# Context and key weights by halves of channels, products of zeros in PE's first waits, paired 64-row low terms, and new orders in a two-layer gated cross-attention kernel

## The chip, the cores and the metric

One Trainium2 chip, all 8 of its cores. The batch of 32 sequences is cut into 8 shares of 4, and every core computes its share alone; the cores don't exchange anything. The time is that of the slowest core, in device microseconds. Each core has TensorE (PE), VectorE (DVE), ScalarE (ACT), GpSimd (POOL) and SyncE (SP), which here issues all loads and stores.

## The reference

Two layers; each adds a gated cross-attention and a gated feed-forward part to `x` (32 x 112 x 256), with one context `ctx_768` (32 x 375 x 192). Everything is in float32.

```python
x = x + tanh(g_xattn[0]) * L0_xattn(layernorm(x), ctx_768, Wq, Wk, Wv, Wo, bo)     # 4 heads of 64
x = x + tanh(g_ffn[0])   * L0_ffn(layernorm(x), W, b, lora...)                     # W + low rank weight
x = x + tanh(g_xattn[1]) * L1_xattn(layernorm(x), ctx_768, Wq, bq, Wk, bk, Wv, bv)  # 1 head of 256
x = x + tanh(g_ffn[1])   * L1_ffn(layernorm(x), W_qkv, W_gate, W_experts, ...)     # 16 heads of 16, and 2 of 8 experts
```

What the change touches is in the first attention: `kp = kv @ Wk.T` and `vp = kv @ Wv.T`, with 192 channels of context on the contracted side and 256 on the other.

## The kernel before, in words

Nothing loops on the chip: every engine has a list of steps, written out by hand in the order in which it works them off, and semaphores between the engines (a `Chain` counts the steps that have been done on a buffer). A step has the number of the sequence in its brackets, 0 to 3: `project_k(2)`, `rows_T(n, b)` for the n-th layer norm of sequence b, `scores0(g, b)` for half g of the heads. So the four sequences go through the same steps, shifted against each other.

Float32 products are made of float16 ones. A factor is scaled and cut into a high and a low half (`_hi` by ACT or POOL, `_lo` = scaled value less high half by DVE), and PE adds high x high, low x high and high x low in float32. For keys and values the 192 channels of context stand as 128 + 64 on the partitions, with the last 64 stored twice, so that one product over 128 rows takes high and low of the context at once: `kvA[b][:, 2]` holds the context's high halves on rows 0 to 63 and its low halves on rows 64 to 127, and `kvs` the high halves on rows 64 to 127. `kv_terms` (five terms) gives the products of one output block: `project_k(b)` runs them for two blocks of 375 columns, `project_v(b)` for three chunks of 125 rows and 256 columns.

PE begins with `warm_up`, 13 products of zeros, 512 columns each (L399). A layer norm goes through DVE (`row_stats`), POOL (`rstd`: three small operations, L1490, L1493, L1496), ACT (`normalise`, L875) and PE (`rows_T`, two transposes through products with the identity, L465), then ACT (`xT_hi`) and DVE (`xT_lo`) cut it for the next product. A softmax of the first attention goes through `scores0`, DVE's `max0`, `max0_T`, ACT's `max0_copy`, `scores0_T`, ACT's `exp0` and `probs0_hi`, POOL's `probs0_lo`, and `values0`. The step `project_v(0)` is the first product with the value weights; on PE's rows it is the group `quad<-linw_hi,kvA` of 256 columns that follows `lora_2` (L407).

POOL also makes the weights ready for the second layer: `less_wex(j)`, `less_wqk` and the like subtract the last row of a weight from all others in two operations (L1520, L1521), and `gate_...` multiply by a gate. In the last part ACT weighs the experts' outputs (`weigh_experts`, L971), POOL adds them to `xres` (`add_experts`, L1575), then the attention (`add_attention`, L1580), and SP stores.

PSUM has 8 banks: one for each sequence (`path_ps`) and four that steps share (`quad`). The table `TURNS` names who holds which of these one after the other, and `take` lets PE wait until the holder before is done.

The order of everything is thus set by five lists and by `TURNS`. The functions that the diff touches, with the profile's line numbers:

## Time and profile before

| | us |
|---|---|
| median of 3 runs (133.9 to 134.71) | 134.01 |
| profiled execution | 135.72 |
| its span on the slowest core, core 7 | 133.9 |
| spans of the eight cores | 130.2 to 133.9 |

The profiled execution's time holds what lies around the span as well. All rows of the profile are of core 7, if nothing else is said, and its times count from the start of that core's span. Of PE, a row in order of time has the start of the first product, the time to the modelled end of the last, and `x` how many; since products overlap, how fast they follow one another is read from the starts. In brackets is the idle time ahead of it and who ended it.

### The profile page before, as it was taken

Reading aid. Unit: us, or ns where it says so; the run is one execution under the profiler, and the core shown is the slowest. Engines: PE = TensorE matmul, PEld = TensorE weight load, DVE = VectorE, ACT = ScalarE, POOL = GpSimd, SP = SyncE. Lnnn points to the kernel's source line nnn. Section 1 sums busy time; section 2 is a strip of 40 time slices with the busy share of each in tenths; the row PEclk is TensorE's granted clock in tenths of the full one; section 3 lists DMA queues with packets and bytes.
Section 4 is the critical chain, followed back from the end, with each engine's and each line's share of the span. In section 5 each row is a group of like instructions: output and inputs, shape, how many; then the busy total and the mean of one; then the engine's idle time right before and its main releaser. Section 6 shows DMA issues by size and latency. Waiting matters only on the chain.

```text
span 133.9 us, 3914 instructions; the slowest of 8 cores (130.2 to 133.9 us)
## 1 busy us (share of the span) xinstructions
PE 120.5 (90%) x1485; PEld 90.7 (68%) x1485; DVE 95.6 (71%) x217; ACT 87.1 (65%) x185; POOL 90.9 (68%) x139
## 2 busy tenths in 40 slices
PE   6937998999998999799997999998999999999960
PEld 2213566877786779687986888886866866768750
DVE  0064879985788666389876989889966978596830
ACT  3045696597555879475277767568588988498820
POOL 8745558258998799887372760966065389789592
PEclk9995599999999999999999999999999999999998
DMA  3988999408500066200430036100000000001111
GB/s 83 170 238 275 278 295 317 147 2 206 149 2 5 2 175 191 104 5 0 130 110 0 0 89 206 60 7 0 0 0 0 7 2 0 5 0 39 34 32 42
DMA packets 6398, 11.41 MB, mean 85 GB/s; under 512 B 992, under 2 KB 2424, under 8 KB 6380
## 3 DMA queue, kind: packets, MB, share of 16 engines
q1 hardware_dynamic: 6380, 11.16, 29.1%
q8 instruction: 12, 0.20, 0.6%
q14 instruction: 6, 0.05, 0.1%
HBM read 10.70 MB, written 0.46 MB: 83 GB/s over the span
## 4 chain that ended last, share of the span: by engine, by line
PE 59%; DVE 9%; POOL 8%; ACT 8%; DMA 6%; issue 6%; SPq 2%; POOLq 1%; ACTq 0%; DVEq 0%
PE path_ps L382 23%; PE quad L382 20%; DMA ctf<-in_ctx_T 6%; PE quad L636 4%; PE quad L444 4%; DVE mx L1217 4%; POOL ln_rs L1493 2%; PE quad L617 2%; PE path_ps L465 2%; POOL p_lo L1504 2%; POOL ln_sh L1496 1%; ACT xn L875 1%; PE quad L512 1%; PE quad L641 1%; DVE ln_st L1189 1%
## 5 line engine op out<-in xcount | busy, mean ns | idle before, releaser
L1575 POOL TENSOR_TENSOR xres<-xres,lin 112x256 f32<-112x256 f32 x32 | 27.0, 845 | 8.5 <-ACT lin L971 7.0
L971 ACT ACTIVATE lin<-quad,cgS 112x256 f32<-112x256 f32 x32 | 13.4, 473 | 5.8 <-PE quad L382 5.7
L1504 POOL TENSOR_TENSOR p_lo<-pT,p_hi 125x896 f16<-125x896 f32 (+1 forms) x8 | 11.6, 1461 | 4.2 <-ACT p_hi L903 4.2
L875 ACT ACTIVATE xn<-xres,ln_sh,ln_rs 112x255 f32<-112x255 f32 (+1 forms) x16 | 9.6, 598 | 6.2 <-POOL ln_sh L1496 6.0
L382 PE MATMUL quad<-wexs_hi,xT_hi 128*112 128x512 f16 x32 | 12.4, 387 | 0.0
L382 PE MATMUL quad<-wexs_hi,xT_lo 128*112 128x512 f16 x32 | 12.1, 379 | 0.0
L382 PE MATMUL quad<-wexs_lo,xT_hi 128*112 128x512 f16 x32 | 12.1, 379 | 0.0
L1299 DVE TENSOR_REDUCE mx<-quad 112x8 f32<-112x896 f32 x8 | 8.6, 1087 | 3.4 <-PE quad L617 3.3
L1493 POOL TENSOR_TENSOR ln_rs<-ln_ve,cst 112x1 f32<-112x1 f32 x16 | 9.3, 579 | 2.4
L1307 DVE TENSOR_TENSOR p_lo<-pT,p_hi 112x896 f16<-112x896 f32 x8 | 9.9, 1245 | 1.3 <-ACT p_hi L960 1.3
L1490 POOL TENSOR_SCALAR ln_ve<-ln_mv 112x1 f32<-112x1 f32 x16 | 4.7, 291 | 8.7 <-DVE ln_mv L1192 7.9
L465 PE MATMUL path_ps<-cst,xn 112*128 112x112 f32 x32 | 6.5, 285 | 2.7 <-ACT xn L875 2.7
L444 PE MATMUL quad<-kvA,linw_hi 128*128 128x375 f16 x24 | 6.7, 390 | 2.3 <-POOL kvA L1568 2.2
L1182 DVE SCALAR_TENSOR_TENSOR xT_lo<-path_ps,xT_hi 128x224 f16<-128x224 f32 x16 | 6.1, 383 | 3.6 <-ACT xT_hi L857 3.6
L1217 DVE TENSOR_REDUCE mx<-quad 112x2 f32<-112x750 f32 x8 | 7.5, 937 | 1.3 <-PE quad L485 1.1
L1520 POOL TENSOR_TENSOR wex<-wex,last_ex 128x512 f32<-128x512 f32 x4 | 5.1, 1269 | 4.4 <-DMA last_ex<-in_last_rows 4.4
L1135 DVE SCALAR_TENSOR_TENSOR linw_lo<-lin,linw_hi 128x512 f16<-128x512 f32 x5 | 3.5, 700 | 6.2 <-ACT linw_hi L818 6.2
L952 ACT ACTIVATE pT<-quad 112x896 f32<-112x896 f32 x8 | 7.4, 924 | 0.7 <-PE quad L641 0.5
L960 ACT ACTIVATE p_hi<-pT 112x896 f16<-112x896 f32 x8 | 7.5, 954 | 0.4 <-PE path_ps L382 0.4
L893 ACT ACTIVATE pT<-quad 125x896 f32<-125x896 f32 (+1 forms) x8 | 5.8, 727 | 2.9 <-PE quad L512 2.7
L1496 POOL TENSOR_SCALAR ln_sh<-ln_mv,ln_rs 112x1 f32<-112x1 f32 x16 | 5.5, 347 | 2.7 <-POOL ln_rs L1493 2.7
L636 PE MATMUL quad<-early 32*112 32x224 f16 x96 | 7.1, 262 | 0.0
(210 smaller groups left out, 448.6 us busy)
## 6 DMA issues: line engine op xcount, KB each, us to landing
wex<-in_w_exp SPq DMA_DIRECT2D x4, 512.0 KB, 6.2
...
```

What stands on the lines that cost most here:

```text
L382: last = mm(o, w, m, start=(n == 0), stop=(n == len(terms) - 1))
L444: end = mm(o[:, m, 0:LK], *terms[m][n], start=(n == 0), stop=(n == 4))
L465: end = pe.transpose(bank(b)[:, c * LQ:(c + 1) * LQ], xn[b][:, c * P:(c + 1) * P], ident[0:LQ, 0:LQ])
L636: mm(o_half[0:LQ, n, c * 2 * LQ:(c + 1) * 2 * LQ], (k2_hi, k2_hi, k2_lo)[t][b][r, c, :], (q2_hi, q2_lo, q2_hi)[t][b][r, c].rearrange("p s ...
L875: act.activation(xn[b][:, 0:w], xres[:, b, 0:w], ACT.Identity, bias=ln_sh[b][:], scale=ln_rs[b][:])\
L971: act.activation(part[:, e, :], shared("EFHI"[j], b)[0:LQ, 0, n * D:(n + 1) * D], ACT.Identity, scale=cgS[b][:, e:e + 1]).then_inc(weighed ...
L1217: dve.tensor_reduce(mx0[b][:].rearrange("p (r j) -> p r j", r=2)[:, :, g], shared("ab"[g], b)[0:LQ, :, 0:LK], AX.X, ALU.max).then_inc(sh0[ ...
L1299: dve.tensor_reduce(mx2[b][:].rearrange("p (n w) -> p n w", n=4)[:, 2 * g:2 * g + 2, 0:4], shared("st"[g], b)[0:LQ, :, 0:4 * LQ].rearrange ...
L1307: tt(p2(p_lo, b)[:, 2 * g:2 * g + 2, :, 0:LQ].rearrange("p n i q -> p (n i) q"), p2T(b)[:, 2 * g:2 * g + 2].rearrange("p n i q -> p (n i) q"),
L1493: pool.tensor_tensor(ln_rs[b][:], ln_ve[b][:], minus_half, ALU.pow).then_inc(path.sem(b), 1)
L1504: pool.tensor_tensor(p0(p_lo, b)[:, :, cs, :, 0:LQ].rearrange("p r c j q -> p r (c j) q"), p0T(b)[:, :, cs].rearrange("p r c (j q) -> p r ...
L1575: pool.tensor_tensor(xres[:, b], xres[:, b], part[:, e, :], ALU.add).then_inc(added.sem(b), 1)
```

## The change

1. The context and the key weights of the first layer are loaded in two halves (channels 0 to 127, and the 64 last ones stored twice), each with its own semaphore, and the key weights are cut by halves: a step more on ACT and on DVE. SP issues loads in another order.
2. `keep_clock` is new: two products of zeros with 512 columns into a bank that nobody holds then. Eight calls stand in PE's list: four behind the warm-up, and one each ahead of `project_k(1)`, `lora_1`, `lora_2` and `scores0(0, 1)`. Its argument has no use in it.
3. The fifth of the terms was the low weight with all 128 rows of `kvA[b][:, 2]`, so low x high and low x low. It is now `low_term`: 64 rows, low weight x high context only, on rows 0 to 63 for one block and on rows 64 to 127 for another. In `project_k` the two blocks' terms stand next to each other. In `project_v` those of chunks 0 and 2 do, and that of chunk 1 stands alone.
4. The lists of all engines and `TURNS` are new from front to end. In PE's list `rows_T(0, 0)` goes ahead of `project_k(0)`.

```diff
-            def load_ctx_T(b):
-                sp.dma_start(ctf[b], ctx_T[b]).then_inc(ct_in.sem(b), DMA)
+            def load_ctx_T(n, b):
+                sp.dma_start(ctf[b][:, n], ctx_T[b][:, n]).then_inc(ct_in[n].sem(b), DMA)
...
-            def load_wk():
-                sp.dma_start(lin[:, WK], w_lin[:, WK]).then_inc(wk_in, DMA)
+            def load_wk(n):
+                sp.dma_start(lin[:, WK, n], w_lin[:, WK, n]).then_inc(wk_in[n], DMA)
...
+            def keep_clock(n):
+
+                for _ in range(2):
+                    mm(bank(2), zeros[:, 0:P], zeros[:], start=True, stop=True)
...
+            def low_term(half, cs, ks, w, b):
+
+                r = slice(half * HD0, (half + 1) * HD0)
+                return lin_lo[r, w, 1, cs], (kvA[b][r, 2, ks], kvs[r, b, ks])[half]
...
             def project_k(b):
-                pe.wait_ge(*wk_s.after("hi"))
+                pe.wait_ge(*wk_s[0].after("hi"))
...
                     if n == 3:
                         pe.wait_ge(*ctT[1].after("lo", b))
+                        pe.wait_ge(*wk_s[1].after("hi"))
+                    if n == 4:
+                        pe.wait_ge(*wk_s[1].after("lo"))
                     for m in range(KD):
-                        end = mm(o[:, m, 0:LK], *terms[m][n], start=(n == 0), stop=(n == 4))
+                        w, x = terms[m][n] if n < 4 else low_term(m, slice(m * P, (m + 1) * P), slice(0, LK), WK, b)
+                        end = mm(o[:, m, 0:LK], w, x, start=(n == 0), stop=(n == 4))
...
-                for c in range(NKC):
-                    end = group(shared("v", b)[0:LKP, c // 2, c % 2 * D:(c % 2 + 1) * D],
-                                kv_terms(WV, slice(0, D), slice(c * LKP, (c + 1) * LKP), b, False))
-                end.then_inc(vps.sem(b), 1)
+
+                def terms(c):
+                    o = shared("v", b)[0:LKP, c // 2, c % 2 * D:(c % 2 + 1) * D]
+                    for n, (x, w) in enumerate(kv_terms(WV, slice(0, D), slice(c * LKP, (c + 1) * LKP), b, False)[0:4]):
+                        mm(o, x, w, start=(n == 0), stop=False)
+
+                def last(c, half):
+                    w, x = low_term(half, slice(0, D), slice(c * LKP, (c + 1) * LKP), WV, b)
+                    return mm(shared("v", b)[0:LKP, c // 2, c % 2 * D:(c % 2 + 1) * D], x, w, start=False, stop=True)
+
+                terms(0)
+                terms(2)
+                last(0, 0)
+                last(2, 1)
+                terms(1)
+                last(1, 0).then_inc(vps.sem(b), 1)
...
             warm_up()
+            keep_clock(4)
+            keep_clock(3)
+            keep_clock(2)
+            keep_clock(6)
+            rows_T(0, 0)
             project_k(0)
-            rows_T(0, 0)
+            keep_clock(1)
             project_k(1)
```

The first steps of PE before: the warm-up, `project_k(0)` (375 columns), `rows_T(0, 0)` (out of `xn`), `project_k(1)`.

```order
L399 MATMUL path_ps<-zeros 128x512 x13
L444 MATMUL quad<-kvA,linw_hi 128x375 x4
L444 MATMUL quad<-kvA,linw_lo 128x375 x2
L444 MATMUL quad<-kvA,linw_hi 128x375 x2
L444 MATMUL quad<-kvA,linw_lo 128x375 x2
L465 MATMUL path_ps<-cst,xn 128x112 x2
L444 MATMUL quad<-kvA,linw_hi 128x375 x4
L444 MATMUL quad<-kvA,linw_lo 128x375 x2
L444 MATMUL quad<-kvA,linw_hi 128x375 x2
L444 MATMUL quad<-kvA,linw_lo 128x375 x2
```

And now. L411 is `keep_clock`, L498 `rows_T`, L465 `project_k`.

```order
L406 MATMUL path_ps<-zeros 128x512 x13
L411 MATMUL path_ps<-zeros 128x512 x8
L498 MATMUL path_ps<-cst,xn 128x112 x2
L465 MATMUL quad<-kvA,linw_hi 128x375 x4
L465 MATMUL quad<-kvA,linw_lo 128x375 x2
L465 MATMUL quad<-kvA,linw_hi 128x375 x2
L465 MATMUL quad<-kvA,linw_lo 128x375
L465 MATMUL quad<-kvs,linw_lo 128x375
L411 MATMUL path_ps<-zeros 128x512 x2
```

Eight products of zeros follow the thirteen of the warm-up; the transposes stand ahead of the first key product, and that ends in a pair of which one half reads `kvs`.

The end of `project_v(0)` on PE before, with `scores0(1, 0)` (L485) behind it:

```order
L382 MATMUL quad<-linw_lo,kvA 125x256
L382 MATMUL quad<-linw_hi,kvA 125x256
L382 MATMUL quad<-linw_lo,kvA 125x256
L382 MATMUL quad<-linw_hi,kvA 125x256 x2
L382 MATMUL quad<-linw_lo,kvA 125x256
L382 MATMUL quad<-linw_hi,kvA 125x256
L382 MATMUL quad<-linw_lo,kvA 125x256
L382 MATMUL quad<-linw_hi,kvA 125x256 x2
L382 MATMUL quad<-linw_lo,kvA 125x256
L382 MATMUL quad<-linw_hi,kvA 125x256
L382 MATMUL quad<-linw_lo,kvA 125x256
L485 MATMUL quad<-keys,qx_hi 112x375 x2
```

And the same now (L477 full terms, L481 low terms), with `scores0(1, 0)` in L518:

```order
L477 MATMUL quad<-linw_hi,kvA 125x256 x2
L477 MATMUL quad<-linw_lo,kvA 125x256
L477 MATMUL quad<-linw_hi,kvA 125x256 x3
L477 MATMUL quad<-linw_lo,kvA 125x256
L477 MATMUL quad<-linw_hi,kvA 125x256
L481 MATMUL quad<-linw_lo,kvA 125x256
L481 MATMUL quad<-linw_lo,kvs 125x256
L477 MATMUL quad<-linw_hi,kvA 125x256 x2
L477 MATMUL quad<-linw_lo,kvA 125x256
L477 MATMUL quad<-linw_hi,kvA 125x256
L481 MATMUL quad<-linw_lo,kvA 125x256
L518 MATMUL quad<-keys,qx_hi 112x375 x2
```

Twelve full products are left of fifteen, then a pair of half-row products, four full ones, and a half-row one alone.

POOL's list between the norms of the first layer's end and the second layer's start, before. `ln_ve`, `ln_rs` and `ln_sh` with a sequence's number are one `rstd`; `wex<-wex,last_ex` twice is `less_wex(1)`:

```order
L1520 TENSOR_TENSOR wex<-wex,last_ex 128x512
L1521 TENSOR_TENSOR wex<-wex,last_ex 127x512
L1564 TENSOR_SCALAR wvg<-wvg,th 128x2x256
L1489 MEMSET xn3 112x1
L1490 TENSOR_SCALAR ln_ve3<-ln_mv3 112x1
L1493 TENSOR_TENSOR ln_rs3<-ln_ve3,cst 112x1
L1496 TENSOR_SCALAR ln_sh3<-ln_mv3,ln_rs3 112x1
L1490 TENSOR_SCALAR ln_ve2<-ln_mv2 112x1
L1493 TENSOR_TENSOR ln_rs2<-ln_ve2,cst 112x1
L1496 TENSOR_SCALAR ln_sh2<-ln_mv2,ln_rs2 112x1
L1490 TENSOR_SCALAR ln_ve0<-ln_mv0 112x1
L1493 TENSOR_TENSOR ln_rs0<-ln_ve0,cst 112x1
```

And now:

```order
L1536 TENSOR_TENSOR ln_rs3<-ln_ve3,cst 112x1
L1539 TENSOR_SCALAR ln_sh3<-ln_mv3,ln_rs3 112x1
L1533 TENSOR_SCALAR ln_ve2<-ln_mv2 112x1
L1536 TENSOR_TENSOR ln_rs2<-ln_ve2,cst 112x1
L1539 TENSOR_SCALAR ln_sh2<-ln_mv2,ln_rs2 112x1
L1563 TENSOR_TENSOR wex<-wex,last_ex 128x512
L1564 TENSOR_TENSOR wex<-wex,last_ex 127x512
L1533 TENSOR_SCALAR ln_ve0<-ln_mv0 112x1
L1536 TENSOR_TENSOR ln_rs0<-ln_ve0,cst 112x1
L1539 TENSOR_SCALAR ln_sh0<-ln_mv0,ln_rs0 112x1
```

`less_wex(1)` stood ahead of `rstd(1, 3)`, and stands between `rstd(2, 2)` and `rstd(3, 0)` now.

## Rows read from the trace of the kernel before

**Rows 1.** The page: busy shares of the slowest core, then PE clock and DMA in 40 slices.

```profile
PE 120.5 (90%) x1485; PEld 90.7 (68%) x1485; DVE 95.6 (71%) x217; ACT 87.1 (65%) x185; POOL 90.9 (68%) x139
...
PEclk9995599999999999999999999999999999999998
...
GB/s 83 170 238 275 278 295 317 147 2 206 149 2 5 2 175 191 104 5 0 130 110 0 0 89 206 60 7 0 0 0 0 7 2 0 5 0 39 34 32 42
```

**Rows 2.** Cores: span and mean granted clock.

```profile
core 2: 131.2 us, clock 0.995
...
core 4: 132.2 us, clock 0.983
...
core 7: 133.9 us, clock 0.971
```

**Rows 3.** Core 7, two stretches: length; PE, PEld, DVE, ACT, POOL busy; clock; DMA share; GB/s.

```profile
19.00:72.00 53.00, 49.02 (x672) 40.84 (x672) 40.17 (x88) 35.16 (x72) 40.20 (x57) 1.00 0.35 104
72.00:129.40 57.40, 56.86 (x760) 43.68 (x759) 46.46 (x111) 43.27 (x98) 37.10 (x50) 1.00 0.09 27
```

**Rows 4.** Core 7, PE in order of time: start us, duration us, and what.

```profile
1.18 5.67 PE L399 MATMUL path_ps<-zeros 128*128 128x512 f16 x13 [1.18 <-DVE zeros L1131]
9.02 1.07 PE L444 MATMUL quad<-kvA,linw_hi 128*128 128x375 f16 x4 [2.18 <-POOL kvA L1568]
...
12.86 0.61 PE L465 MATMUL path_ps<-cst,xn 112*128 112x112 f32 x2 [0.97 <-ACT xn L875]
...
19.05 0.43 PE L382 MATMUL quad<-linw_hi,kvA 128*125 128x256 f16 x2
```

**Rows 5.** Core 2, PE in order of time: project_k(0) and project_v(0).

```profile
8.61 1.12 PE L444 MATMUL quad<-kvA,linw_hi 128*128 128x375 f16 x4 [1.71 <-POOL kvA L1568]
...
16.57 0.43 PE L382 MATMUL quad<-linw_hi,kvA 128*125 128x256 f16 x2
```

**Rows 6.** Core 2, one stretch: columns as in rows 3.

```profile
10.00:12.00 2.00, 0.69 (x5) 0.21 (x3) 0.81 (x3) 1.11 (x2) 1.48 (x4) 1.00 0.90 265
```

**Rows 7.** Core 4, PE in order of time: project_v(0).

```profile
17.20 0.40 PE L382 MATMUL quad<-linw_hi,kvA 128*125 128x256 f16 x2
```

**Rows 8.** Core 7, ACT in order of time.

```profile
11.57 0.51 ACT L862 ACTIVATE kvs<-ctf 64x375 f16<-64x375 f32 x1 [1.46 <-DMA ctf<-in_ctx_T]
12.11 0.60 ACT L875 ACTIVATE xn<-xres,ln_sh,ln_rs 112x256 f32<-112x256 f32 x1
...
13.76 0.79 ACT L857 ACTIVATE keys<-quad 128x750 f16<-128x750 f32 x1
14.43 0.63 ACT L818 ACTIVATE linw_hi<-lin 128x512 f16<-128x512 f32 x1
...
17.95 0.37 ACT L837 ACTIVATE t<-path_ps 4x256 f32<-4x256 f32 x1 [0.17 <-PE path_ps L403]
```

**Rows 9.** Core 7, PE in order of time: end of project_v(0), scores0(1,0), project_q(1).

```profile
20.52 0.27 PE L382 MATMUL quad<-linw_hi,kvA 128*125 128x256 f16 x1
20.62 0.27 PE L382 MATMUL quad<-linw_lo,kvA 128*125 128x256 f16 x1
20.83 0.37 PE L485 MATMUL quad<-keys,qx_hi 64*112 64x375 f16 x2
21.13 0.22 PE L382 MATMUL path_ps<-xT_hi,linw_hi 128*128 128x112 f16 x1
```

**Rows 10.** Core 7, PE in order of time: scores0_T(0,0), rows_T(2,1), rows_T(3,0).

```profile
24.29 0.32 PE L512 MATMUL quad<-qx_hi,keys 64*125 64x112 f16 x4 [0.18 <-DVE mx L1217]
...
56.09 0.41 PE L465 MATMUL path_ps<-cst,xn 112*128 112x112 f32 x2 [0.91 <-ACT xn L875]
...
71.44 0.41 PE L465 MATMUL path_ps<-cst,xn 112*128 112x112 f32 x2 [0.77 <-ACT xn L875]
```

**Rows 11.** Core 7, POOL in order of time: less_wqk.

```profile
51.44 1.27 POOL L1520 TENSOR_TENSOR wqk<-wqk,last 128x512 f32<-128x512 f32 x1
```

**Rows 12.** Core 7, POOL in order of time: add_attention(3).

```profile
130.99 0.72 POOL L1580 TENSOR_TENSOR xres<-xres,oatt 112x256 f32<-112x256 f32 x1
```

552 lines of the change are left out of this document (282 added, 270 removed), and 8 rows, old and new, of the table TURNS.

## The prediction

> **What bounds the kernel now.** I read the page first, then the cores, PE's rows in order of time, and ACT's and POOL's rows where PE waits. PE is busy for 120.5 of 133.9 us [rows 1], and in two stretches of very different kind: from 72.0 to 129.4 us it is busy 56.86 of 57.40 us, from 19.0 to 72.0 only 49.02 of 53.0 [rows 3]. So behind 72 us nothing but PE's own work counts; before that 4.0 us of waits can be won, and no more. Ahead of 19 us PE runs 13 products of zeros to 6.85, idles 2.18 us for the first context, and 0.97 us for the first normalised rows [rows 4]. In that time its granted clock falls to the lower level (1.2 of 2.4 GHz, the fives in PEclk) [rows 1].
>
> The step to watch is project_v(0). On core 7 it starts at 19.05 [rows 4], on core 2 at 16.57 [rows 5], on core 4 at 17.20 [rows 7]. From there to the end of the span [rows 2] they need 133.9 - 19.05 = 114.9, 131.2 - 16.57 = 114.6 and 132.2 - 17.20 = 115.0 us. The rest is the same length everywhere, so the time is the slowest core's start of project_v(0), plus 114.9, plus what lies around the span.
>
> The profiled execution took 135.72 us, 1.8 more than its span. The median of the three runs is 134.01, 1.7 less. Core 7 is also 1.7 us behind the next core (133.9 against 132.2) [rows 2]. So the median may be a run without such a late core, or a run with one that the profiler did not lengthen. The rows cannot tell; I take the middle, and this weighs on the first term.
>
> **The change part by part.** *Start.* Core 2 idled 1.71 us ahead of project_k(0) [rows 5] and its clock stayed at 2.4 GHz [rows 6]; core 7 idled 2.18 [rows 4] and lost it. The first eight added products (four calls of keep_clock) stand behind the warm-up, at 512 columns / 2.4 GHz = 0.21 us each: 1.7 us, so PE's idle time shrinks to about 0.5 us against the old start at 9.02, if the first data came as before. They come differently: rows_T(0,0) is now first, its x lies behind 500 KB of loads instead of 224, and ACT takes both halves of the key weights first. I place it near 9.6, an idle time of 1.0, still under core 2's 1.71. So the clock should hold, but where it is granted sooner the zeros end sooner, and the margin shrinks.
>
> With the clock held, ACT sets the end of this phase. The second context is complete after 1416 KB, before after 1302; 114 KB at 238 to 278 GB/s [rows 1] are 0.4 to 0.5 us, so ACT's 11.57 [rows 8] becomes 12.0. From there ACT has ctxT_hi(1), keys_hi(0), wq_hi, normalise(0,1), keys_hi(1), lora_t1, wv_hi, xT_hi(0,1), q_hi(0): 0.51 + 2 x 0.79 + 2 x 0.63 + 0.60 + 0.37 + 2 x 0.36 = 5.0 [rows 8] (the 0.36 for the two cuts of 224 columns is an estimate from the like-sized 0.37), about 0.5 less since neighbours overlap; then scores0(0,0) with 0.3, and two hand-overs. PE's own work fits beside it, calls 1, 5 and 7 of keep_clock too: they stand where PE would wait for ctxT_lo, lora and q_hi. That is 12.0 + 5.1 = 17.1 for project_v(0): **-1.9** against core 7, but only -0.3 against a core like core 4, whose context came a little sooner. Taken: -1.9 for the profiled run, **-1.1** for the median. Bounds: -1.9 and +0.5, the latter where the clock falls all the same.
>
> *Pairs of 64-row low terms.* In project_k the two low-low products of 375 columns run at once on the two halves of the array, in project_v two of three do. Saved: one of 375 columns in project_k(2) and (3), 2 x 0.16, and one of 256 columns, which follow one another at 0.10 to 0.11 us [rows 9], in four project_v: 0.44. Together 0.75. But a change between full and half rows has a price: the last full product at 20.62 is followed only at 20.83, 0.10 late; the pair of 375 columns is followed at 21.13, 0.30 instead of 0.16 later, 0.14 late [rows 9]. Counted along PE's list of steps from project_v(0) on, the number of rows changes 52 times before and 68 times now (each project_v is left and entered twice, since its single low term stands alone). 16 x 0.10 = 1.65 (0.10 to 0.14 each). Net **+0.9**. Bounds: -0.75 if the changes cost nothing or fall into waits, +1.5 at 0.14.
>
> The Trainium skill, page TensorEngine Tiling (Array Packing), section Key Properties, says that a change of tiling mode drains TensorE; the 0.10 and 0.14 above agree. The same page's Theoretical Speedup gives up to 2x for a contraction of at most 64 rows; by that alone the term would be the -0.75.
>
> *keep_clock(0)* stands ahead of scores0(0,1), two products, 0.43 us. It covers the wait of 0.18 ahead of scores0_T(0,0) [rows 10]; the rest is on the path: **+0.2**. Bounds 0 and +0.43.
>
> *New orders from 19 to 72 us.* Of the 4.0 us of idle time [rows 3] the two largest pieces are 0.91 ahead of rows_T(2,1) and 0.77 ahead of rows_T(3,0) [rows 10]; both wait for ACT's xn, that for POOL. The first follows from less_wqk, two like subtractions, the first of 1.27 us [rows 11], between rstd(2,0) and rstd(2,1). Now one probs0_lo(1,3) stands there and less_wqk goes behind rstd(1,2); between ffn0(1) and rows_T(2,1) PE also has project_v(3), project_o(2) and query_keys(0). That wait should go; so should those ahead of values0(1) and out0_T(1), which now have project_k(3), project_q(3), scores0(1,3) and project_o(0) ahead of them. What is late next: project_o(2) has only rows_T(2,0) between out0_T(2) and itself, while ACT and DVE still make its two operands: 0.5 new. And rstd(3,0) now stands behind less_wex(1), again 2 x 1.27 on POOL. From rstd(2,2)'s end that is 2.5 plus rstd and normalise, about 2; PE has rows_T(2,2), sums1(1), query_keys(2), about 2.3 plus its lead. I count 1.4 for it. 4.0 - 1.9 = **-2.1**. Bounds -4.0 (all waits gone) and +1.5.
>
> *After 72 us and the end.* PE had 0.54 us of waits there, so orders can only lose. POOL's last steps were add_attention(2), add_experts(3,3), add_attention(3); now add_experts(3,3) comes ahead of both attentions, and add_attention(2) is one more step of 0.72 [rows 12] between the last expert and the last store. ACT also weighs experts(3,2) ahead of the last probs2_hi, for which values2(3) waits. **+0.5**, bounds 0 and +1.5.
>
> The stores and the other loads carry nothing: of the moved loads the one with a new wait ahead of it is layer1, queued on SP behind load_experts(0), which waits for the split of the third context; PE needs it only at layer1_A, past the middle of the stretch, and gate_wo, which now waits for a later load of Wo, stands on POOL well ahead of the first project_o.
>
> Sum on the profiled execution: 133.9 - 1.9 + 0.9 + 0.2 - 2.1 + 0.5 = 131.5 of span, 133.3 with the 1.8 around it. On the median: 134.0 - 1.1 + 0.9 + 0.2 - 2.1 + 0.5 = **132.4**.
>
> **Rivals.** *A. The orders give nothing back.* Idle time in the first stretch moves to other steps; for it speaks that 16 rstd steps on POOL lie on nearly every path there and none got shorter. 134.0 - 1.1 + 0.9 + 0.2 + 0.5 = 134.5.
> *B. POOL becomes the bound (slower).* rows_T(3,0) waits for the whole less_wex(1): 2.5 us on the path, and the gains elsewhere stay at 1.0. The term is +1.5 in place of -2.1: 136.0. It decides as soon as rstd(2,2) ends less than 1 us ahead of rows_T(2,2), so that PE brings no lead. Against it: PE's list gives rows_T(2,2) more cover than before.
> *C. The zeros do not hold the clock* on some core, since rows_T(0,0) is later than I place it. Then project_k(1) is at 1.2 GHz (ten products of 0.31 in place of 0.16 us, 1.6 us more), and the start term is +0.5: 134.0. So the change would not do what it is named for.
> *D. The changes of row count fall into waits*, where they cost nothing; the pairs give 0.75. 132.4 - 1.65 = 130.8. Against it: in the rows they show as gaps between products without any wait.
>
> **How the numbers follow.** Chances: the sum 0.42, A 0.22, B 0.15, C 0.13, D 0.08. About 1% is what a measurement of this kernel can tell from no change: 132.7 to 135.3. Of the sum's 0.42 I put 0.05 into that band, since it lies close to its edge. Faster 0.37 + 0.08 = 0.45, within 1% 0.05 + 0.22 + 0.13 = 0.40, slower 0.15. The range leaves out B and spans the others, 130.6 to 135.0; the sum's own is 131.0 to 133.4.
>
> **What would show it.** Right: PEclk without fives ahead of 20 us on every core; project_v(0) at about 17 on the slowest; gaps of 0.1 us around each low term (L465, L481), and about 115 us from project_v(0) to the end less 0.5; PE idle about 2 us between project_v(0) and rows_T(3,0), most of it ahead of rows_T(3,0). Wrong: a clock that falls, ACT's list late against the second context, a wait on POOL's subtractions over 2 us, or PE idle in the second stretch by more than 1.5 us.

## Result, and the profile after

| | before | after |
|---|---|---|
| median, us | 134.19 (133.9 to 134.71) | 136.4 (135.96 to 138.19) |
| ratio, 95% interval | | 1.0149 (1.0096 to 1.0202) |
| spans of the eight cores in the profile, us | 130.2 to 133.9 | 131.8 to 134.3 |

The changed kernel is 1.5% slower; the forecast was 132.4, faster, in a range that ends at 135.0. In some runs of these kernels the cores of one die run at a lower clock: the comparisons leave those out, and of four experiments (e4, e12, e15, e16) only such a profile exists, so that their times stand here without rows (of e12 and e16 some steps are told, on cores that kept the clock).

One profile holds one execution, and the slowest core of it can be an outlier. I therefore also give the **mean core**: the spans of all cores in all runs that count, averaged, less the same of the kernel before on the same chip. Before it is 131.04 us, its slowest core 132.3 on average (131.2 to 133.1 in 27 runs), so the 133.9 of the profile that the forecast was made on [rows 2] was a late one. After, the mean core is +2.3. (That of e11 and e12 is from three runs each.)

The page of the profile after, the same rows as [rows 1]:

```profile
PE 122.5 (91%) x1501; PEld 90.0 (67%) x1501; DVE 94.2 (70%) x218; ACT 86.6 (64%) x186; POOL 92.9 (69%) x139
...
PEclk9996899999999999999999999999999999999999
...
GB/s 59 176 253 263 275 290 216 11 132 332 34 5 0 0 133 275 193 132 127 83 0 0 0 23 216 2 0 5 0 0 5 2 7 0 0 39 0 39 0 68
```

PE is busy 2.0 us longer. The fives in PEclk, the granted clock in tenths, have become a 6 and an 8: on this core the clock still falls, for a shorter time. A block of loads that stood in the tenth and eleventh slice, with 206 and 149 GB/s, and another from the fifteenth on (175, 191, 104) now come as 332 in the tenth, and as 133, 275, 193, 132, 127 and 83 from the fifteenth to the twentieth.

Core 7, the stretches that answer to [rows 3], cut at project_v(0) and at rows_T(3,0):

```profile
19.23:72.93 53.70, 50.92 (x690) 40.71 (x688) 40.31 (x89) 34.33 (x70) 42.87 (x60) 1.00 0.36 109
72.93:130.60 57.67, 56.43 (x744) 43.18 (x744) 44.39 (x108) 43.08 (x99) 37.40 (x50) 1.00 0.07 20
```

Idle in the first stretch: 2.8 us, before 4.0. But the stretch is no shorter, since PE is busy 1.9 us longer in it. In the second, idle is 1.24 instead of 0.54.

Core 7, PE in order of time, as [rows 4]:

```profile
5.48 1.89 PE L411 MATMUL path_ps<-zeros 128*128 128x512 f16 x8
10.03 0.38 PE L498 MATMUL path_ps<-cst,xn 112*128 112x112 f32 x2 [2.66 <-ACT xn L916]
...
19.23 0.43 PE L477 MATMUL quad<-linw_hi,kvA 128*125 128x256 f16 x2
```

The added products end at 7.37, and PE waits longer than before (2.66 for 2.18 us), now for the normalised rows. On cores 5 and 7 the granted clock then falls to the lower level (1.2 GHz), from about 11.1 to 14.5 us; on the six others it stays at 2.4 GHz. project_v(0) starts at 16.45 to 17.77 on those six, at 18.64 and 19.23 on the two. Before it had started at 15.8 to 17.2 on seven cores and at 19.05 on the eighth.

### The profile page after: what moved, and what is told of

It is laid out like the page before. It is cut to its first block, busy times and chain, and to the rows that moved or that the text cites. A ratio compares the mean times of both kernels' runs of the same rounds, so it can differ in the third digit from the quotient of the medians.

```text
span 134.3 us, 3957 instructions; the slowest of 8 cores (131.8 to 134.3 us)
## 1 busy us (share of the span) xinstructions
PE 122.5 (91%) x1501; PEld 90.0 (67%) x1501; DVE 94.2 (70%) x218; ACT 86.6 (64%) x186; POOL 92.9 (69%) x139
## 4 chain that ended last, share of the span: by engine, by line
PE 73%; DVE 7%; POOL 7%; issue 4%; DMA 3%; ACT 2%; SPq 1%; POOLq 1%; DVEq 0%
PE path_ps L389 21%; PE quad L389 20%; PE quad L465 5%; PE quad L477 5%; PE quad L545 4%; PE quad L669 4%; DMA xres<-in_x 3%; PE path_ps L498 2%; PE quad L650 2%; PE path_ps L411 2%; POOL ln_rs L1536 2%; PE quad L518 2%; PE quad L481 1%; POOL ln_sh L1539 1%; DVE ln_st L1231 1%
## 5 line engine op out<-in xcount | busy, mean ns | idle before, releaser
L1618 POOL TENSOR_TENSOR xres<-xres,lin 112x256 f32<-112x256 f32 x32 | 26.5, 830 | 17.0 <-ACT lin L1012 15.6
L1349 DVE TENSOR_TENSOR p_lo<-pT,p_hi 112x896 f16<-112x896 f32 x8 | 10.2, 1280 | 2.9 <-ACT p_hi L1001 2.9
L1536 POOL TENSOR_TENSOR ln_rs<-ln_ve,cst 112x1 f32<-112x1 f32 x16 | 10.3, 641 | 2.4
L1231 DVE BATCH_NORM_STATS2 ln_st<-xres 112x6 f32<-112x256 f32 x16 | 6.8, 424 | 6.1 <-DMA xres<-in_x 5.8
L1533 POOL TENSOR_SCALAR ln_ve<-ln_mv 112x1 f32<-112x1 f32 x16 | 5.5, 345 | 6.0 <-DVE ln_mv L1234 5.2
L498 PE MATMUL path_ps<-cst,xn 112*128 112x112 f32 x32 | 6.0, 268 | 3.8 <-ACT xn L916 3.8
L859 ACT ACTIVATE linw_hi<-lin 128x512 f16<-128x512 f32 (+1 forms) x6 | 3.3, 552 | 6.2 <-DMA lin<-in_w_lin 6.2
L498 PEld LDWEIGHTS path_ps<-cst,xn 112*128 112x128 f32 x32 | 3.6, 142 | 5.5 <-issue 3.7
```

The lines of the kernel that those rows point to most:

```text
L498: end = pe.transpose(bank(b)[:, c * LQ:(c + 1) * LQ], xn[b][:, c * P:(c + 1) * P], ident[0:LQ, 0:LQ])
L1231: dve.bn_stats(ln_st[b][:], xres[:, b]).then_inc(path.sem(b), 1)
L1349: tt(p2(p_lo, b)[:, 2 * g:2 * g + 2, :, 0:LQ].rearrange("p n i q -> p (n i) q"), p2T(b)[:, 2 * g:2 * g + 2].rearrange("p n i q -> p (n i) q"),
L1536: pool.tensor_tensor(ln_rs[b][:], ln_ve[b][:], minus_half, ALU.pow).then_inc(path.sem(b), 1)
L1618: pool.tensor_tensor(xres[:, b], xres[:, b], part[:, e, :], ALU.add).then_inc(added.sem(b), 1)
```

## Experiments

Ratios are against the kernel before on the same chip; none of these kernels leaves out part of the computation. In order of the question that they answer:

| | ratio | interval | mean core |
|---|---|---|---|
| after | 1.0149 | 1.0096 to 1.0202 | +2.3 |
| e1 full low terms | 1.0095 | 1.0054 to 1.0135 | +0.83 |
| e10 pairs alone | 1.0104 | 1.0046 to 1.0162 | +0.72 |
| e4 new start | 1.0090 | 1.0053 to 1.0127 | +1.27 |
| e3 zeros alone | 0.9972 | 0.9936 to 1.0009 | -0.04 |
| e14 no zero steps | 1.0144 | 1.0100 to 1.0189 | +1.84 |
| e6 four zero steps | 1.0025 | 0.9986 to 1.0064 | +1.15 |
| e13 undivided loads | 1.0183 | 1.0105 to 1.0262 | +1.83 |
| e11 lora behind | 1.0345 | 1.0266 to 1.0423 | +2.35 |
| e12 all mended | 1.0166 | 1.0095 to 1.0236 | +1.64 |
| e2 more zeros | 1.0294 | 1.0244 to 1.0344 | +2.92 |
| e5 loads held | 1.0046 | 1.0006 to 1.0086 | +1.39 |
| e8 new orders | 0.9959 | 0.9923 to 0.9996 | -0.46 |
| e9 orders and zeros | 0.9998 | 0.9959 to 1.0037 | -0.38 |
| e7 two steps moved | 1.0225 | 1.0173 to 1.0277 | +3.00 |
| e15 undivided, mended | 1.0035 | 0.9998 to 1.0072 | +0.01 |
| e16 and loads held | 0.9965 | 0.9919 to 1.0010 | -0.20 |

### The pairs of 64-row terms

**e1_full_low**: the changed kernel with the old fifth term, in `project_v` too.

```diff
-                        w, x = terms[m][n] if n < 4 else low_term(m, slice(m * P, (m + 1) * P), slice(0, LK), WK, b)
+                        w, x = terms[m][n]
```

> The changed kernel with its low-low terms as full products of 128 rows again; all else stays. Theory 1 (a change of row count has its own price): from project_v(0) on, the trace of the changed kernel has 13 more such changes than before and 1.8 us more at them, and saves 0.7 us of columns. Undone, the kernel should be 1.1 us faster: 135.3 in place of 136.4 us, and the length behind project_v(0) falls from 115.6 to 114.5. Rival (two products at once pay, the changes fall into waits): 0.7 us slower, 137.1.

Measured: 1.0095, mean core 1.5 us better than after. Core 3, the stretch from project_v(0) to rows_T(3,0), columns as in [rows 3]:

```profile
17.15:69.87 52.72, 49.62 (x690) 41.68 (x689) 40.43 (x90) 34.22 (x71) 42.70 (x60) 1.00 0.39 122
```

PE is busy 49.6 us here, 50.9 with pairs: 1.3 us less with as many instructions. What the pairs cost is seen at the end of project_v(0) in the changed kernel, core 4 (PE in order of time):

```profile
17.27 0.27 PE L477 MATMUL quad<-linw_hi,kvA 128*125 128x256 f16 x1
17.47 0.32 PE L481 MATMUL quad<-linw_lo,kvA 64*125 64x256 f16 x1
17.48 0.32 PE L481 MATMUL quad<-linw_lo,kvs 64*125 64x256 f16 x1
17.73 0.43 PE L477 MATMUL quad<-linw_hi,kvA 128*125 128x256 f16 x2
```

The two half products start 0.01 us apart, so they do run at once. But the first starts 0.20 behind a full product that would be followed after 0.11, and the next full one 0.25 behind the pair: 0.09 and 0.14 lost to save 0.11. PE's list behind project_v(0) has 68 such changes after, 52 before and 52 in this run. At those without idle time ahead of them the gaps add up to 5.5 us in 63 or 64 places after, 4.2 in 47 before, 3.6 in 46 in this run. The columns saved are 0.67.

**e10_pairs_alone**: the kernel before, with `low_term` and the new `project_k` and `project_v` bodies and nothing else.

```diff
-                        end = mm(o[:, m, 0:LK], *terms[m][n], start=(n == 0), stop=(n == 4))
+                        w, x = terms[m][n] if n < 4 else low_term(m, slice(m * P, (m + 1) * P), slice(0, LK), WK, b)
+                        end = mm(o[:, m, 0:LK], w, x, start=(n == 0), stop=(n == 4))
```

> The kernel before with the paired 64-row low terms and nothing else. Theory 1 (each change of row count costs 0.13 us): from project_v(0) on 13 to 16 more changes, 1.8 to 2.0 us, less 0.7 us of saved columns: 1.1 to 1.3 us slower, ratio 1.009. Rival (pairs pay where they stand in the old orders): ratio 0.995.

Measured: 1.0104, mean core +0.72. Gaps at changes of row count 5.74 us (60) against 4.18 (47): +1.56, less 0.67 of columns is +0.9, and 0.2 of that falls into waits (the one ahead of rows_T(2,1) is 0.64 instead of 1.09). So the term is +0.7 in the old orders. In the new ones I put it at 1.15 with e1's traces: from project_v(0) to the end the changed kernel takes 115.2 us without its waits for code (below), e1 114.0 on the six cores without them. The mean core of e1 would make it 1.5. Both runs show a loss, and none of the gain that halving the columns suggests.

### The start: zeros, loads, lora

**e4_new_start**: loads, zero steps and order of the changed kernel up to project_v(0); behind it the old orders and `TURNS`, with the old low terms.

```diff
             project_v(0)
-            scores0(1, 0)
-            lora_3()
-            project_q(1)
...
+            scores0(1, 0)
+            project_q(1)
+            lora_3()
```

> The changed kernel's loads in halves, its zeros and its order of work on every engine up to project_v(0); from there on the orders, the low-low terms and the turns of the banks of the kernel before. Theory 3 (the loss is half in the start, half behind it): project_v(0) between 16.5 and 19.2 as in the changed kernel, 114.7 us behind it as before, so 135.4. Rival (the new start costs nothing, all of the loss is in the new orders and the pairs): 134.2. Rival (the whole loss is the start): 136.4.

Measured: 1.0090, mean core +1.27. The new start alone loses 1.3 us where I had forecast a gain.

**e3_zeros_alone**: the kernel before with a longer warm-up, so that PE idles less without any other change.

```diff
-        WARM = 13
+        WARM = 21
```

> The kernel before with 21 in place of 13 products of zeros in its warm-up and nothing else: the part of the change that the prediction counted on most, alone. Theory 2: seven of the eight cores lost the clock before; with it held project_k(1) takes 1.6 us less, the slowest project_v(0) moves from 19.0 to about 17, and the time from 134.2 to 133.0 or less. Rival (the first loads and ACT's list set project_v(0)): the clock holds and the time stays at 134.2.

Measured: 0.9972 (0.9936 to 1.0009), mean core -0.04. All eight cores keep 2.4 GHz up to 120 us. In the profile before only core 2 did: core 7 was at the lower level from 10.1 to 16.9 us, the six others for half as long. Core 4 before, columns as in [rows 3]:

```profile
8.00:10.00 2.00, 1.09 (x4) 0.45 (x5) 1.18 (x4) 0.92 (x3) 1.40 (x3) 0.56 0.96 299
10.00:12.00 2.00, 1.99 (x8) 0.76 (x5) 0.41 (x2) 0.58 (x2) 0.79 (x2) 0.59 0.97 266
```

Core 7 in this run, PE in order of time:

```profile
8.73 1.07 PE L444 MATMUL quad<-kvA,linw_hi 128*128 128x375 f16 x4 [1.36 <-POOL kvA L1568]
...
16.73 0.43 PE L382 MATMUL quad<-linw_hi,kvA 128*125 128x256 f16 x2
```

That is 2.3 us sooner for project_v(0) than [rows 4] has on this core, but on all cores it is 15.5 to 16.7 against 15.8 to 17.2 without the late one: 0.6 us on average. From there to the end this run takes 115.0 us, before 114.6, so the mean core gains nothing. Holding the clock is worth 0.4 us of the median, between -0.1 and 0.9 by the interval. A core as late as core 7 does come again: in e8, which keeps the old start, one is at the lower level for 6.8 us and starts project_v(0) at 19.03.

**e14_no_zero_steps**: the changed kernel without any call of `keep_clock`.

```diff
-            keep_clock(4)
-            keep_clock(3)
-            keep_clock(2)
-            keep_clock(6)
...
-            keep_clock(1)
...
```

> The changed kernel without any of its eight keep_clock steps. Theory 2b (the four behind the warm-up do hold the clock in this order, where PE's first data come 0.4 us later than before): PE idles 3.5 us and more ahead of rows_T(0,0), all cores lose the clock before 12 us, project_k(0) and project_k(1) run at the lower level, project_v(0) at 17.5 to 19.5 on most cores: 0.5 to 1 us slower than without the four mid steps alone (ratio 1.0025), so 1.007 to 1.010. Rival (the clock is worth nothing here, since the loads set project_v(0)): as without the mid steps, 1.0025.

Measured: 1.0144, as slow as with them (mean core +1.84 for +2.3). Core 4, PE in order of time:

```profile
9.49 0.48 PE L498 MATMUL path_ps<-cst,xn 112*128 112x112 f32 x2 [2.85 <-ACT xn L908]
...
17.18 0.43 PE L477 MATMUL quad<-linw_hi,kvA 128*125 128x256 f16 x2
```

Every core idles 2.4 to 4.0 us there and loses the clock; project_v(0) comes at 17.2 to 18.9.

**e6_four_zero_steps**: the four calls behind the warm-up stay, 1, 5, 7 and 0 go.

```diff
-            keep_clock(1)
...
-            keep_clock(5)
...
-            keep_clock(7)
...
-            keep_clock(0)
```

> The changed kernel without keep_clock 1, 5, 7 and 0; the four calls behind the warm-up stay. Theory 3 (between project_k(1) and project_v(0) PE itself is the bound, so zeros there lie on the path): project_v(0) comes 0.9 us sooner against project_k(1) (4.2 to 4.7 in place of 5.1 to 5.6 us), and 0.4 more is saved behind it: 135.1 in place of 136.4. Rival (they fill waits, as the prediction has it): project_v(0) stays, only keep_clock(0)'s 0.2 to 0.4 comes back: 136.1. Second rival (they hold the clock): more cores at the lower level ahead of 20 us, over 136.4.

Measured: 1.0025, mean core +1.15: half of the loss is gone. From project_k(1) to project_v(0) the cores take 4.9 us on average, 5.4 after, 4.1 to 4.7 before on all but core 7. In the changed kernel, core 0, PE in order of time, the zeros stand in the chain:

```profile
13.54 0.60 PE L411 MATMUL path_ps<-zeros 128*128 128x512 f16 x2
14.74 0.59 PE L415 MATMUL path_ps<-dax,ldT 100*4 100x256 f32 x2 [0.60 <-DMA uaT<-in_up_auxT]
...
16.10 0.59 PE L411 MATMUL path_ps<-zeros 128*128 128x512 f16 x2
16.63 0.63 PE L419 MATMUL path_ps<-t,luT 4*50 4x256 f32 x2
17.48 0.43 PE L477 MATMUL quad<-linw_hi,kvA 128*125 128x256 f16 x2
```

lora_1 waits 0.60 for its load with project_q(0) queued behind it, and the zeros at 16.10 stand between project_q(0) and lora_2. In e6, core 0 and then core 5:

```profile
14.55 0.60 PE L415 MATMUL path_ps<-dax,ldT 100*4 100x256 f32 x2 [0.37 <-DMA uaT<-in_up_auxT]
```

```profile
22.18 0.37 PE L518 MATMUL quad<-keys,qx_hi 64*112 64x375 f16 x2 [0.40 <-ACT qx_hi L894]
```

The wait for the load stays. In the place of keep_clock(0) PE now waits 0.30 to 0.40 us, so those two products had cost next to nothing. Of the 1.15 us, 0.5 show between project_k(1) and project_v(0); where the rest lies the single profile does not tell. e6 against e14 puts the four calls behind the warm-up at a gain of 0.7, and the other four cost about as much or more: together they win nothing.

**e13_undivided_loads**: contexts and key weights as one transfer each, on one semaphore; the splits still by halves.

```diff
-            def load_ctx_T(n, b):
-                sp.dma_start(ctf[b][:, n], ctx_T[b][:, n]).then_inc(ct_in[n].sem(b), DMA)
+            def load_ctx_T(b):
+                sp.dma_start(ctf[b], ctx_T[b]).then_inc(ct_in[0].sem(b), DMA)
```

> The changed kernel with each context and the key weights loaded by one transfer again (the splits on ACT stay in halves); the rest of the order of loads stays. Theory 6 (smaller pieces move slower): between 6 and 10 us the queue moved 271 KB per us before and 217 in the changed kernel, so that 0.16 MB less had landed at 10 to 12 us, 0.6 us of loading. Undivided, the rate should be 260 to 270 again, the loads behind the contexts (queries, lora, values) land 0.6 us sooner, lora_1 wait no more, and project_v(0) come 0.5 to 0.7 sooner: ratio 1.010 where the changed kernel had 1.015. Rival (the rate is what the order of the loads and the other cores leave, not the size of the pieces): 217 stays, 1.015.

What landed from 6 to 10 us on core 4: before, after, and in this run.

```profile
DMA packets 805, 1.05 MB, mean 262 GB/s; under 512 B 240, under 2 KB 455, under 8 KB 805
```

```profile
DMA packets 830, 0.81 MB, mean 203 GB/s; under 512 B 245, under 2 KB 758, under 8 KB 830
```

```profile
DMA packets 684, 0.97 MB, mean 243 GB/s; under 512 B 241, under 2 KB 368, under 8 KB 684
```

About as many packets carry less, because 758 instead of 455 are under 2 KB. Core 4 shows it most; on core 7 the means before and after are 249 and 246 GB/s. On the mean of the cores 2229 KB had landed by 12 us before, 2070 after, 2227 here. All cores keep the clock, rows_T(0,0) comes at 8.6 to 9.25 (after 8.94 to 10.03), project_v(0) at 16.9 on average (after 17.6). The mean core gains 0.5, yet the ratio is 1.0183, no better than after: cores 0 and 7 stop 1.1 and 2.0 us inside query_keys(0), which is the next question but one.

The Trainium skill, page Perfetto Trace Analysis, section DMA Optimizations, says that transfers under 2 KB carry an overhead each, and that splitting may let some work start sooner. The trace of core 4 agrees with the first half (262 against 203 GB/s), that of core 7 hardly shows it; the second half did not come true here, since rows_T(0,0) and project_v(0) both start later with the halves.

**e11_lora_behind**: e6, and lora's load put behind the value weights', with the old order of project_q(0), lora_1, lora_2 on PE and ACT (and one step of DVE, `row_stats(0, 3)`, further back).

```diff
-            lora_1()
-            rows_T(0, 1)
             project_q(0)
-            lora_2()
+            lora_1()
+            rows_T(0, 1)
             scores0(0, 0)
+            lora_2()
```

> The changed kernel without keep_clock 1, 5, 7 and 0 (4.6 to 5.3 us from project_k(1) to project_v(0), 4.9 in the mean), and now with load_wv ahead of load_lora and with the order of before between project_k(1) and project_v(0): project_q(0) ahead of lora_1 on PE, wv_hi and q_hi(0) ahead of lora_t1 on ACT. Theory 3 (what is left of the late start is lora_1, that waits for its load with project_q(0) queued behind it): 4.4 us as in the kernel before, 0.5 less, ratio 0.998 to the kernel before where it was 1.0025. Rival (the loads in halves and the pair in project_k set it): 4.9 stays.

Measured: 1.0345, the slowest. From project_k(1) to project_v(0) it takes 5.05 to 6.1 us: project_q(0), first now, waits for DVE instead. Core 0, PE in order of time, then its stretches of 2 us:

```profile
14.39 0.22 PE L389 MATMUL path_ps<-xT_hi,linw_hi 128*128 128x112 f16 x1 [0.74 <-DVE linw_lo L1173]
```

```profile
18.00:20.00 2.00, 2.00 (x14) 1.44 (x12) 1.80 (x5) 0.75 (x2) 1.58 (x2) 0.73 1.11 319
20.00:22.00 2.00, 2.00 (x8) 1.57 (x7) 1.00 (x2) 1.36 (x2) 1.69 (x4) 0.50 0.84 301
```

On this core the granted clock is at the lower level for 10.2 us behind that, and on core 2 for 3.4. The mending fell: undoing the wait on lora's load alone makes another operand the last.

**e12_all_mended**: e11 with the old low terms and 21 products in the warm-up.

```diff
-        WARM = 13
+        WARM = 21
```

> The changed kernel with everything undone that the runs so far charge with a loss: full 128-row low terms, no keep_clock 1, 5, 7 and 0, the order of before between project_k(1) and project_v(0), and 21 in place of 13 products of zeros in the warm-up. What stays of the change: loads and splits in halves, rows_T(0,0) ahead of project_k(0), the new orders. If the list of losses is complete, it equals the kernel with the new orders and 21 zeros alone (about 0.993 of the kernel before). Rival (the loads in halves or rows_T(0,0) in front cost by themselves): project_k(1) later than 11.1 to 12.6, ratio 0.998 or more.

Measured: 1.0166. From project_k(1) to project_v(0) 5.0 to 5.5 us on cores 0, 1 and 3. With the clock and the pairs out of the way, e11's order still loses.

### A wait for PE's own code

**e2_more_zeros**: the changed kernel with `WARM = 21`, to hold the clock on every core.

```diff
-        WARM = 13
+        WARM = 21
```

> The changed kernel with 21 in place of 13 products of zeros in the warm-up, 1.7 us more of them. Theory 2 (the late start is the clock's): cores 5 and 7 of the changed kernel idled 2.4 to 2.7 us ahead of rows_T(0,0), lost the clock and began project_v(0) at 18.6 and 19.2, the others at 16.5 to 17.8. With the idle time under 1 us no core should lose it, the slowest project_v(0) be at 17.8, and the time 1.3 us shorter: 135.1. Rival (loads and ACT's list set the start whatever the clock is): the granted clock rises, project_v(0) stays at 19 on the slowest core, 136.4.

Measured: 1.0294. The start did what it should: all cores hold 2.4 GHz ahead of 55 us, project_v(0) comes at 16.9 to 17.6. But a new thing appears. Core 0, in the middle of the products of project_o(2), whose operands are all there:

```profile
57.51 0.32 PE L389 MATMUL path_ps<-linw_hi,oT_lo 128*112 128x256 f16 x1 [2.47 <-issue]
```

"issue" means that nothing in the profile made it wait. The changed kernel has the same, shorter; core 0, PE's weight loads in query_keys(0):

```profile
55.45 0.10 PEld L389 LDWEIGHTS path_ps<-xT_hi,A_lo 128*128 128x128 f16 x1
56.28 0.10 PEld L389 LDWEIGHTS path_ps<-xT_hi,A_hi 128*128 128x128 f16 x1 [0.74 <-issue]
```

The page of each kernel lists a queue for instructions, the same in both:

```profile
q8 instruction: 12, 0.20, 0.6%
```

Twelve packets of 16,384 bytes. On core 0 of the changed kernel one of them ends at 54.79, 1.5 us ahead of PE's next instruction at 56.28; over the ten stops of this kind in both kernels it is 1.35 to 1.6. Before, the packet of this place had landed at 49.3 to 51.3 us (54.1 on the late core 7); after, at 52.7 to 55.6. From 50 to 54 us the data queue of core 0 moved 230 to 290 GB/s, out of 3 MB of loads that were issued from 44.3 to 50.5 (four contexts for layer 1 and two expert pairs); before it had fallen to about 120 by 50 us. So the code comes late behind the data: a reading from times, which the next run tests.

**e5_loads_held**: e2, with SP waiting for project_o(2) ahead of the last four big loads.

```diff
+            def hold(b):
+                sp.wait_ge(*path.after("o.ps", b))
...
+            hold(2)
             load_experts(2)
```

> The kernel with 21 products of zeros (138.4 us), and one thing more: SyncE waits for project_o(2) before it issues the loads of expert pairs 2 and 3 and of the contexts 3 and 1 for layer 1, about 2.3 MB. Theory 4 (PE waits for its own code): in that kernel PE stops for up to 2.5 us in the middle of project_o(2), between two products of one group, at 55 to 57.5 us, while a 16 KB load of instructions ends 1.4 us ahead of PE's next product on the core that waits longest; the data queue moves 160 to 290 GB/s then. With the big loads held back the instructions come in time: no gap inside a step on any core, and the time falls to the slowest project_v(0), 17.6, plus 115.1 plus 1.8 = 134.5. Rival (the gap is a wait for an operand, or for the clock): the gap stays, 138.4.

Measured: 1.0046 against 1.0294. Core 0, project_o(2) again: it waits for its operand and then runs through.

```profile
54.45 0.29 PE L393 MATMUL path_ps<-linw_hi,oT_hi 128*112 128x256 f16 x1 [0.77 <-DVE oT_lo L1228]
54.57 0.27 PE L393 MATMUL path_ps<-linw_lo,oT_hi 128*112 128x256 f16 x1
54.68 0.27 PE L393 MATMUL path_ps<-linw_hi,oT_lo 128*112 128x256 f16 x1
```

No core has a gap inside project_o or query_keys, and the packet lands at 50.8 to 53.9 us, where e2 has 52.5 to 56.1. The one edit was to the loads, and PE's gaps went: that the loads hold up the code is shown. The wait on SP has a price: on four cores sums1(1) waits 0.5 to 1.1 us for a context that now comes late. In the changed kernel itself these gaps are 0 to 0.8 us a core, 0.35 to 0.45 on average.

### The orders

**e8_new_orders**: the old start, no zeros, no pairs; behind project_v(0) the new lists of all engines and the new `TURNS` (with the two holders of `k0` and `k1` swapped to fit the old start).

```diff
-    "k0 a0 b0 c0 b1 k2 d1 k3 b3 v2 A0 F0 G2 q0 F1 H1 G3 p1 I1 t3 H3 q3 I3",
+    "k0 a0 b0 b1 c0 d0 k2 d1 b2 v2 b3 a3 A0 d3 G0 s0 H0 q0 t1 t2 p0 H1 s3 F3 q3 I3",
...
```

> The complement of the kernel with the new start: the kernel before, with its loads, its order up to project_v(0), its full low terms and no added zeros; behind project_v(0) the changed kernel's orders on every engine and its turns of the banks. Theory: the orders alone are a gain, 1.5 us of waits less ahead of rows_T(3,0), 1.4 more behind it, the tail 0.75 shorter: 0.9 us, 133.3 in place of 134.2. Rival (they give nothing back): 134.2. Rival (the loss is here): over 135.

Measured: 0.9959 (0.9923 to 0.9996), the only kernel of all whose interval lies below 1; mean core -0.46. Core 4, columns as in [rows 3], and the wait ahead of rows_T(3,0):

```profile
16.48:68.97 52.49, 49.25 (x687) 41.54 (x687) 40.32 (x88) 34.26 (x71) 42.08 (x61) 1.00 0.45 126
68.97:126.70 57.73, 56.43 (x744) 43.18 (x744) 44.43 (x109) 43.02 (x99) 37.47 (x50) 1.00 0.07 20
```

```profile
68.97 0.41 PE L465 MATMUL path_ps<-cst,xn 112*128 112x112 f32 x2 [1.19 <-ACT xn L875]
```

PE's waits between project_v(0) and rows_T(3,0), counted from gaps between starts (which hold more than the idle time of [rows 3]), are 4.3 to 5.2 us, before 5.7. Behind it 1.3 us are idle (57.73 - 56.43), most of them the 1.11 ahead of values2(3). The tail gets shorter: from PE's last product to the end 3.8 us, before 4.56.

**e9_orders_and_zeros**: e8 with `WARM = 21`.

```diff
-        WARM = 13
+        WARM = 21
```

> The kernel with the new orders alone (ratio 0.996 to the kernel before) with 21 in place of 13 products of zeros in its warm-up; no loads in halves, no pairs, no keep_clock. If the two gains add, the new orders behind project_v(0) (113.9 to 114.2 us in place of 114.7) and the clock held on every core (project_v(0) at 15.5 to 16.7), the ratio is 0.996 x 0.997 = 0.993, 0.9 us less than before. Rival (eight more instructions move PE's wait for its own code into this kernel, as they did in the changed one): a gap inside a step at 50 to 56 us, ratio over 1.

Measured: 0.9998, mean core -0.38. The two small gains do not add; code waits of 0.7 and 0.8 us show on cores 3 and 5.

**e7_two_steps_moved**: the changed kernel with the two steps on which I had put new waits moved: POOL's `less_wex(1)` behind `rstd(3, 0)`, ACT's `weigh_experts(3, 2)` behind `probs2_hi(1, 3)`.

```diff
-            less_wex(1)
             rstd(3, 0)
+            less_wex(1)
...
-            weigh_experts(3, 2)
             probs2_hi(1, 3)
+            weigh_experts(3, 2)
```

> The changed kernel with two steps moved back by a place: on POOL less_wex(1) behind rstd(3,0), on ACT weigh_experts(3,2) behind probs2_hi(1,3). Theory 5 (the two largest waits of PE in the changed kernel come from these two): the 1.36 us ahead of rows_T(3,0) and the 1.10 us ahead of values2(3) fall to about 0.3 each, 1.8 less in all; what is late next (the split of expert pair 1, the last sums of the experts on POOL) costs at most 0.5, so 135.0 in place of 136.4. Rival (PE waits for something else there, or the wait moves on): 136.4.

Measured: 1.0225, slower than without it. The wait ahead of rows_T(3,0) is gone; the next step waits longer. Core 4: PE ahead of scores1(2), then DVE, then POOL.

```profile
73.32 0.53 PE L389 MATMUL path_ps<-kvA,qx_hi 128*112 128x375 f16 x2 [1.81 <-DVE qx_lo L1282]
...
69.57 2.99 DVE L1177 SCALAR_TENSOR_TENSOR wqks_lo<-wqk,wqks_hi 128x1024 f16<-128x1024 f32 x1
...
68.97 1.28 POOL L1563 TENSOR_TENSOR wex<-wex,last_ex 128x512 f32<-128x512 f32 x1
70.20 1.28 POOL L1564 TENSOR_TENSOR wex<-wex,last_ex 127x512 f32<-127x512 f32 x1
```

In e8, core 4, the same DVE step with nothing like it on POOL:

```profile
66.92 1.23 DVE L1135 SCALAR_TENSOR_TENSOR wqks_lo<-wqk,wqks_hi 128x1024 f16<-128x1024 f32 x1
```

About 3 us instead of 1.23, on all eight cores, and DVE's `qx_lo` stands behind it. The wait ahead of values2(3) is 1.07, in the changed kernel 1.10 (both by gaps between starts). On DVE `norm2(2)`, the division of sequence 2 by its softmax's sums (L1359), stands ahead of the operand that values2(3) needs (L1349); ACT's weighing is not the cause, since its half of that operand was done at 125.93. Core 4, DVE:

```profile
126.31 0.42 DVE L1359 TENSOR_TENSOR oatt<-path_ps,rec 112x256 f32<-112x256 f32 x1
126.65 1.46 DVE L1349 TENSOR_TENSOR p_lo<-pT,p_hi 112x896 f16<-112x896 f32 x1
```

### Is the list of losses complete?

**e15_undivided_mended**: the changed kernel with e13's loads, e1's full low terms and e6's four zero steps. What is left of the change are the orders, four zero steps and the splits by halves.

```diff
-            def load_ctx_T(n, b):
+            def load_ctx_T(b):
...
+                        w, x = terms[m][n]
...
-            keep_clock(1)
```

> The changed kernel with undivided loads, full 128-row low terms and no keep_clock 1, 5, 7 and 0. What stays of it: rows_T(0,0) ahead of project_k(0), lora_1 ahead of project_q(0), eight more zeros behind the warm-up, the splits of the key weights in halves, the new orders. If the list of losses is complete now (pieces of loads 0.7, mid zeros 0.5, pairs 1.2 us of the mean core's 2.3), the mean core is at the kernel before or 0.1 to 0.4 us below it, as with the new orders alone: ratio 0.994 to 1.000. Rival (PE's wait for its code inside query_keys(0) takes it back on the slowest core, as with undivided loads alone): ratio 1.005 or more, and a gap of 0.5 us or more there on some core.

Measured: 1.0035 (0.9998 to 1.0072), mean core +0.01: of the 2.3 us nothing is left. But the orders alone stand at -0.46 (e8), so about 0.5 us of loss is still in what stays of the new start or in waits for code, and no run here divides it: the list is not complete.

**e16_and_loads_held**: e15 with e5's wait on SP, and `load_ctx_n(1)` ahead of it.

```diff
+            load_ctx_n(1)
+            hold(2)
             load_experts(2)
...
-            load_ctx_n(1)
```

> The same, and SyncE waits for project_o(2) ahead of the loads of expert pairs 2 and 3 and context 3 for layer 1 (context 1 is loaded ahead of that wait, since sums1(1) came late without it). Theory 4: no gap inside a step at 53 to 58 us on any core, the length behind project_v(0) 113.9 to 114.2 everywhere, the slowest core 1 us sooner than without the wait where that has gaps: ratio 0.990 to 0.995. Rival (the held loads come too late for the experts or for sums1(3)): a new wait of 0.5 us or more behind 70 us, ratio as without it.

Measured: 0.9965 (0.9919 to 1.0010), mean core -0.20. No gap for code is left from 53 to 58 us (one of 1.4 stands in values0(1) on core 1). It is not measurably faster than before, and not better than e8, the best version here.

## Why the prediction was wrong

On the mean core the change sums to +1.3 (start, e4) + 1.15 (pairs, e1) - 0.5 (orders and end, e8) + 0.4 (code, after's profile) = +2.35; measured +2.3. That it comes so near is partly luck: with 0.7 (e10) or 1.5 (e1's mean core) for the pairs it would be 1.9 or 2.7.

- **Start: this step failed.** Forecast -1.1 on the median, measured +1.3, outside its upper bound of +0.5. Three sentences of it were wrong. First, the 1.9 of the profiled run was that of one late core: the 17.1 that I worked out for project_v(0) is what the cores with a held clock show (17.15 on average of six), but the seven other cores before stood at 16.6 on average, though six of them had lost the clock too, for half as long. Holding it on every core won 0.6 us at project_v(0) and 0.4 of the median (e3), where I had put 1.1. Second, "ACT sets the end of this phase" and "PE's own work fits beside it, calls 1, 5 and 7 too": PE's chain lora_1, project_q(0), lora_2 set it, with the zeros in it (e6: 0.5 of 5.4 us). I had counted lora_1's load as there; it came 0.35 to 0.6 us late on four cores. Third, "if the first data came as before" was corrected for their order only, not for the rate, which the halves lowered (7% less landed by 12 us on the mean core, e13). And the clock did fall on two cores, as rival C has it: rows_T(0,0) waited 2.10 and 2.66 us there, and 1.48 to 1.94 on the six others, not 1.0.
- **Pairs.** Mechanism and sign right, the size near: +0.7 (e10) to +1.15 (e1's traces) for +0.9. The 16 more changes that I counted are there, and 0.67 of columns is saved for 0.75. (16 x 0.10 is 1.60, not 1.65.) Rival D fell.
- **keep_clock(0).** Forecast +0.2, measured 0: it lies beside a wait of 0.30 to 0.40 that I did not see, since the new order makes scores0(0,1) wait for ACT.
- **New orders.** Forecast -2.1 with +0.5 behind; measured -0.5 for both (e8). The two new waits were placed rightly, and their size is near. Core 7 of the changed kernel, project_o(2) and rows_T(3,0):

```profile
56.05 0.29 PE L389 MATMUL path_ps<-linw_hi,oT_hi 128*112 128x256 f16 x1 [0.77 <-DVE oT_lo L1224]
...
72.93 0.41 PE L498 MATMUL path_ps<-cst,xn 112*128 112x112 f32 x2 [1.19 <-ACT xn L916]
```

  0.77 for 0.5, and 1.19 for 1.4 (0.85 and 1.36 by gaps between starts). The wait ahead of rows_T(2,1) in [rows 10] went, as forecast. What I missed is what came in its stead: by gaps between starts the stretch's waits fell from 5.7 to 4.2 on average in the changed kernel, where I counted 2.1 less; and of the 4.0 us of idle time, which the profile before has on every core, I had taken all but the two new waits as won: 1.9 left, where 3.0 are on average. Rival A is near to it.
- **After 72 us and the end.** Two errors that nearly cancel. Waits behind rows_T(3,0) rose by some 1.3 us by gaps between starts, to 1.87 (forecast part of +0.5; 1.10 of it ahead of values2(3), not for ACT's weighing, by e7). The end got shorter, not longer, 3.8 us for 4.56. Core 7, POOL's last two steps, as [rows 12]:

```profile
130.46 0.72 POOL L1623 TENSOR_TENSOR xres<-xres,oatt 112x256 f32<-112x256 f32 x1
131.41 0.72 POOL L1623 TENSOR_TENSOR xres<-xres,oatt 112x256 f32<-112x256 f32 x1 [0.23 <-DVE oatt L1359]
```

  add_attention(2) is done while DVE still makes the last operand; it was never on the path.
- **"The rest is the same length on every core."** It was in the profile before (114.4 to 115.0), and the forecast leaned on it. Code waits of 0 to 0.8 us a core end that: 115.1 to 116.1 after. Moving 3 MB of loads was put at nothing.
- **Rival B** gave nearly the measured time, 136.0 for 136.4, by another cause: POOL's subtractions cost 1.4 us as the sum had it, not 2.5.

What stays open: why e6 gains 0.65 us more than its rows show, where e15 loses the 0.5 us that the orders alone win, why the halves lower the rate on some cores and hardly on core 7, and what puts the code's packet behind the data on some cores only.
